# A GNN kernel on one core: the recurrence's constants and first PSUM columns set ahead of the input product's evictions, and an early scratch product on GpSimd

## What was changed

VectorE writes the constants before it waits for the first tile of the input product. It clears the first half's PSUM columns there too. The second half's are cleared between eviction 35 and eviction 36. ScalarE's sigmoid waits for the first signal only; its first copies wait for 28 evictions, those of the second half for the second signal, and its loop for all 36. GpSimd runs one product into a scratch column after its first all-reduce. The loop of the recurrence is as before.

```diff
@@ GpSimd
             pool.wait_ge(s("top_part"), 1)
             pool.partition_all_reduce(wmax[:, 7:8], wmax[:, 6:7], P, bass.bass_isa.ReduceOp.max).then_inc(s("top_all"), 1)
+            pool.tensor_tensor(pool_warm[:], minus_half[:], minus_half[:], ALU.mult)
@@ ScalarE
             act.wait_ge(s("gru_init"), 1)
             nc.scalar.activation(warm[:], scl[:, 1:2], ACT.Sigmoid)
+            act.wait_ge(s("pre_stored"), 28)
...
             put(0, 0, 2).then_inc(s("gru_put_nz0"), 1)
+            act.wait_ge(s("gru_init"), 2)
             for g in (0, 2, 1):
                 put(0, 1, g).then_inc(s(f"gru_put_{'rzn'[g]}1"), 1)
+            act.wait_ge(s("pre_stored"), 36)
             with act.Fori(0, N // 2) as i:
@@ VectorE: the loop of 36 evictions moves from here to behind empty_sums(0)
-            dve.wait_ge(s("pre_stored"), 36)
             link(v.memset(h16[:], 0.0))
...
             link(v.memset(signs[:, 0:4:2], -1.0))
-            for c in range(2):
+
+            def empty_sums(c):
+
                 link(v.memset(psum[:, 4 * c:4 * c + 3, 0:8], 0.0))
                 link(v.tensor_copy(psum[:, 4 * c + 2, 2:8:4], bhhc[:, 8 + 2 * c:10 + 2 * c]))
-            dve.sem_inc(s("gru_init"), 1)
+                dve.sem_inc(s("gru_init"), 1)
+
+            empty_sums(0)
+
+            dve.wait_ge(s("adj_out"), 16)
+            dve.wait_ge(s("invdeg_out"), 16)
+            i = 0
+            for g in range(3):
...
+                        i += 1
+                        if i == 35:
+                            dve.wait_ge(s("pre_stored"), 35)
+                            empty_sums(1)
+
             for c in range(2):
                 dve.sem_inc(s(f"gru_high{c}"), 1)
                 dve.sem_inc(s(f"gru_low{c}"), 1)
```

More of the change, by code:

```diff
@@ L173, in layout @@
         warm = sb("warm", [P, 1])
+        pool_warm = sb("pool_warm", [P, 1])
         agg_scale = sb("agg_scale", [P, NT])
@@ L1039, in _ @@
             link(v.memset(signs[:, 0:4:2], -1.0))
-            for c in range(2):
+            def empty_sums(c):
                 link(v.memset(psum[:, 4 * c:4 * c + 3, 0:8], 0.0))
                 link(v.tensor_copy(psum[:, 4 * c + 2, 2:8:4], bhhc[:, 8 + 2 * c:10 + 2 * c]))
-            dve.sem_inc(s("gru_init"), 1)
+                dve.sem_inc(s("gru_init"), 1)
[4 more added lines that the diff above has]
+            for g in range(3):
+                for j in range(KT):
+                    for n0, n1 in NCH:
+                        dve.wait_ge(s("pre_done"), i + 1)
+                        q = (j // 2) * 6 + g * 2 + j % 2
+                        v.tensor_scalar(pi_v[:, n0:n1, q], psum[:, 4 + i % 4, 0:n1 - n0], -1.0 if g == 1 else 1.0,
+                                        pbias[:, 4 * g + j:4 * g + j + 1], ALU.mult, ALU.add).then_inc(s("pre_stored"), 1)
+                        i += 1
+                        if i == 35:
+                            dve.wait_ge(s("pre_stored"), 35)
+                            empty_sums(1)
             for c in range(2):
```

## The program it belongs to

```python
h = relu(gcn_conv(x, edge_index, W1, b1, N))
h = relu(gcn_conv(h, edge_index, W2, b2, N))
pre_i = h @ W_ih.T + b_ih                      # the input product, 1250 x 1536
def step(h, pi):                               # the recurrence, 1250 steps
    ph = h @ W_hh.T + b_hh
    r = sigmoid(pi[:H] + ph[:H])
    z = sigmoid(pi[H:2*H] + ph[H:2*H])
    n = tanh(pi[2*H:] + r * ph[2*H:])
    return (1 - z) * n + z * h
x = layernorm(x + scan(step, 0, pre_i) @ W_fc + b_fc)
# then a GCN layer with batch norm, a mixture of SAGE experts, and a weighted sum over edges
```

## Where the time went without the edit

| what | value |
|---|---|
| median of three runs | 4949.38 us |
| the three runs | 4938.89, 4949.38, 4949.66 us |
| the profiled execution's own time | 4938.18 us |
| its span in the trace | 4936.1 us |
| busy PE, share of the span | 98% |
| busy DVE, ACT, POOL | 59%, 40%, 17% |
| share of L507 (the recurrence's matmuls) in the chain that ended last | 65% |
| granted TensorE clock, mean of the core | 0.992 |
| start of the first and of the last scan of L1051 | 617.6 and 3809.6 us |

### Profiler output for the unedited kernel

The page is one execution under the profiler, slowest core; times in us unless marked ns, Lnnn a source line. Parts: engine busy times, 40 slices in busy tenths (PEclk is TensorE's granted clock), DMA queues, the critical chain, the costliest instruction groups (busy, mean ns, idle before and its releaser), DMA issues.

```text
span 4936.1 us, 336038 instructions
## 1 busy us (share of the span) xinstructions
PE 4848.5 (98%) x131770; PEld 4189.5 (85%) x131771; DVE 2896.4 (59%) x16568; ACT 1965.2 (40%) x15397; POOL 841.9 (17%) x5073
## 2 busy tenths in 40 slices
PE   8999999999999999999999999999999999999989
PEld 7865599999999999999999999999999445555554
DVE  8733366666666666666666666666666614544551
ACT  0111055555555555555555555555554002122110
POOL 0000022222222222222222222222222000000000
PEclk9999999999999999999999999999999999999989
DMA  2022200000000000000000000000000100011111
GB/s 71 24 75 85 88 5 0 0 0 0 0 0 0 0 0 0 0 0 0 0 0 0 0 0 0 0 0 0 0 0 18 42 17 20 18 37 37 37 41 39
DMA packets 33945, 81.07 MB, mean 16 GB/s; under 512 B 1609, under 2 KB 8099, under 8 KB 33873
## 3 DMA queue, kind: packets, MB, share of 16 engines
q1 hardware_dynamic: 33873, 80.03, 4.5%
HBM read 58.08 MB, written 21.95 MB: 16 GB/s over the span
## 4 chain that ended last, share of the span: by engine, by line
PE 92%; DVE 4%; issue 2%; DVEq 1%; ACT 0%; POOL 0%; POOLq 0%; ACTq 0%
PE psum L507 65%; PE psum L579 8%; PE psum L370 5%; PE psum L591 4%; PE psum L358 4%; PE psum L488 2%; PE psum L565 2%; PE psum L655 2%; DVE r L926 1%; DVE r L921 1%; DVE r L919 1%; PE psum L431 0%; PE psum L470 0%; DVEq L921 0%; DVEq L913 0%
## 5 line engine op out<-in xcount | busy, mean ns | idle before, releaser
L507 PE MATMUL psum<-h,r 128*128 128x16 f16 (+1 forms) x80000 | 3005.5, 181 | 8.7 <-ACT psum L745 4.5
L507 PEld LDWEIGHTS psum<-h,r 128*128 128x128 f16 x80000 | 2637.8, 96 | 9.5 <-DVEq L1045 5.2
L507 PE MATMUL psum<-h,hn 128*128 128x16 f16 (+1 forms) x40000 | 2124.2, 177 | 0.0
L507 PEld LDWEIGHTS psum<-h,hn 128*128 128x128 f16 x40000 | 1592.4, 96 | 0.0
L1051 DVE TENSOR_TENSOR_SCAN psum<-mul_rz,psum 128x6 f32<-128x6 f32 x5000 | 853.9, 171 | 534.5 <-PE psum L507 485.4
L745 ACT COPY psum<-big 128x2 f32 (+1 forms) x7506 | 1002.9, 163 | 0.0
L320 POOL TENSOR_TENSOR upd_add<-upd,signs 128x4 f32<-128x4 f32 x2500 | 499.3, 200 | 2535.0 <-DVE upd L1070 1775.7
L758 ACT ACTIVATE mul_n<-psum 128x2 f32<-128x2 f32 x2500 | 433.3, 173 | 1120.0 <-DVE psum L1051 1120.0
L1070 DVE TENSOR_TENSOR_SCAN upd<-upd_mul,upd_add 128x8 f32<-128x8 f32 x2500 | 417.2, 167 | 301.1 <-ACT upd_mul L763 301.1
L767 ACT ACTIVATE upd_add<-psum 128x2 f32<-128x2 f32 x2500 | 433.1, 173 | 297.4 <-DVE psum L1057 297.4
L1066 DVE TENSOR_TENSOR_SCAN h<-upd_mul,upd_add 128x8 f16<-128x8 f32 x2500 | 424.7, 170 | 169.6 <-POOL upd_add L320 4.5
(11 more groups left out here) (232 smaller groups left out, 2578.0 us busy)
## 6 DMA issues: line engine op xcount, KB each, us to landing
ws<-in_Wl SPq DMA_DIRECT2D x9, 1024.0 KB, 5.4
ws<-in_Wr SPq DMA_DIRECT2D x9, 1024.0 KB, 7.6
edge_counts<-adj SPq DMA_DIRECT2D x5, 1220.7 KB
edge_weights<-big SPq DMA_DIRECT2D x1, 6103.5 KB
adj_rows<-big SPq DMA_DIRECT2D x1, 6103.5 KB
adj<-adj_rows SPq DMA_DIRECT2D x1, 6103.5 KB
big<-edge_counts SPq DMA_DIRECT2D x1, 6103.5 KB
adj<-edge_weights SPq DMA_DIRECT2D x1, 6103.5 KB
```

Of the source, the lines that this page charges most:

```text
L507: m = mm(places, whh16[g][:, part, 2 * kc + k, (2 * c + j) * P:(2 * c + j + 1) * P], state.unsqueeze(1).broadcast_to([P, COPIES, 2 - part] ...
```

## Measured

The kernel needs nearly the same time, 0.27% less.

The kernel with the change took 4930.28 us, the median of seven runs (4927.32 to 4938.86), against 4947.78 us for seven runs of the kernel before (4938.12 to 4949.66). The ratio is 0.9973, with a 95% interval of 0.9963 to 0.9984. The profiled execution of the kernel after happened to be its longest: 4938.86 us, beside 4938.18 us for the profiled one of before. So the two spans say nothing of the gain, and the stretches have to be compared one by one. The lowest of the seven runs fell from 4938.12 to 4927.32 us and the highest from 4949.66 to 4938.86, both by 10.80 us; the median fell by more, 17.5 us, because it lies near the top of the runs before and near the bottom of those after.

What follows compares the result with a forecast made beforehand. The hand-over into the recurrence was taken to lie on the only chain, so savings reach the end: 3.4 + 4.5 = 7.9 us, 4949.4 - 7.9 = 4941.5 us. It said 4940 us, range 4928 to 4946.

Steps and rivals of the forecast that it cites:

- The second term of its sum: Second recurrence step: a scratch product moves GpSimd's slow first product to when nobody waits, worth about 4.5 us.
- the first: Hand-over from input product to recurrence: taking the constants off the chain saves 3.3 to 3.5 us, summed as 3.4.
- the first hole: Between input product and recurrence: TensorE stands still 4.50 us; 1.0 to 1.2 us stay for the last eviction and signals.
- The second hole: Second recurrence step: VectorE waits 4.52 us for GpSimd's first loop product, put down to the switch between all-reduce and product.
- The rival for the other side: Recurrence's 1250 steps settle into another engine phase, 20 ns more each, adding 25 us, about 4966 us; chance of slower 0.05.

Runs made afterwards that it cites:

- the new order alone: The whole change without GpSimd's scratch product; median of ten runs 4940.36 us, ratio 0.9988 against the kernel before.

## Looking back

### Why the prediction was right, and where it was short

The forecast was 4940 us, in a range of 4928 to 4946. The measured median is 4930.28 us, against 4947.78 us for the kernel before, in the range and in its lower part. The forecast shift of the kernel was 7.9 us; in the traces it is 10.27 us; by the medians it is 17.5 us. The second term of its sum was right, the first was too small by 1 us, a third was missing, and that the median came out at 4930 and not some us higher is in part luck.

**The main cause.** The change closes two holes between the input product and the recurrence and so keeps TensorE at full clock. From the start of the last eviction to the end of the recurrence the kernel takes 3188.59 us instead of 3198.86. Of these 10.27 us, 4.37 come from the constants and first copies that no longer stand between the last eviction and the first step; 4.5 come from GpSimd, whose first loop product used to come 6.88 us after its data and now comes 0.10 us after it; about 1.4 us are left for the clock, which was at half behind each hole. The runs add up to the same sum: the scratch product alone shortens this stretch by 5.12 us, matmuls that fill the first hole by 0.78 us more, and the new order, which closes that hole, by 4.37 us more.

**The first hole: right in kind, mis-sized.** The prediction took the last eviction and its signals to stay on the chain with 1.0 to 1.2 us of TensorE's 4.50 us of idle time, and so forecast a gain of 3.4 us; it is 4.37. What is left is 0.09 us from that eviction's start, because TensorE does not wait for its end: the signal that follows it on VectorE, at 612.0 us, releases TensorE at 612.06, while the eviction runs from 611.97 to 612.92. The constants were taken in by VectorE's idle time at the start of the product, as forecast: the product takes 101.05 us before and after.

**The second hole: right.** The prediction put it down to the switch from the all-reduce to ordinary instructions, from a stall of 5.71 us in the other direction. With the scratch product behind the all-reduce alone, VectorE's wait of 4.52 us is gone and the stretch is 5.12 us shorter; with the same product ahead of the all-reduce the wait stays, at 4.70 us. The traces show two instructions named MODIFY_POOL_CONFIG ahead of the product that pays, in the loop at 618.9 us before and behind the all-reduce at 469.1 us after, and 6.7 us pass from them to the product in both kernels. The Trainium skill, "GPSIMD Engine Reference", section 2.1, says that the first call of newly loaded code on this engine pays about 6 us with no instruction in the profile to show for it. The traces agree in kind: idle time of 6.68 and 6.92 us between the all-reduce and the scratch product, shown only as issue. That these us are the loading of code, and not another part of the switch, no trace here shows.

**A term that was not in the sum: the clock.** The trace of before had the granted clock at 0.50 from 616 to 620 us and again from 626 to 630, behind the two holes, and the prediction did not read it. Filling the first hole with matmuls whose result nobody reads, without closing it, kept the clock at 1.00 and gave 0.78 us. A further 0.6 us, by which the scratch product alone gave more than VectorE's wait of 4.52 us, is put down to the clock behind the second hole; no run isolated it. The Trainium skill, "TensorE: Matmul & The Clock Gate", section "What's actually happening", says that the clock falls to half when TensorE has been idle and rises when it is busy; the traces agree, with 0.50 behind TensorE's 4.50 us of idle time and 1.00 where the hole was filled.

**The terms were added as if independent.** That is right for the whole change, but not for the parts. With the new order alone, the second hole grew from 4.52 to 7.21 us, mostly since GpSimd's switch then met two weight loads of 1 MB: with these loads issued later the wait was 5.62 us. Of the 1.1 us that are left, 0.5 is VectorE being ready sooner at full clock, and 0.6 stays open. The order alone was worth only 2.50 us of the stretch, the scratch product alone 5.12 us, both together 10.27.

**The rival for the other side did not occur.** The prediction feared that the 1250 steps settle into another phase between the engines, 20 ns longer each. The step kept its length, 2.5499 us before and 2.5500 us after.

**From 10.3 to 17.5 us.** The part behind the recurrence, unchanged code, took between 1125.8 and 1136.8 us in the seven profiled executions, with TensorE's busy time longer by 11.5 us at a lower granted clock in one pair of them. So a median of seven runs can lie some us off. The lowest of the seven runs and the highest both fell by 10.80 us, near the 10.27 us of the traces; only the median fell by more. The shift of 10.27 us is a ratio of 0.9979, inside the measured interval of 0.9963 to 0.9984. That the other 7 us are this spread and not a gain is argued from these numbers; no run isolated it. The prediction allowed for it by the 10.8 us between the three runs of before.

### What to carry to other kernels

Before a long recurrence, look at the hand-over: what does not need the last result (constants, cleared columns, tables, the first copies) can be set while the stage before still runs, if the engine that sets it has idle time there. GpSimd, after an all-reduce, paid 6.7 us at its next ordinary instruction; where a trace shows such a stall, issue an ordinary instruction when nobody waits, behind the special operation and not ahead of it. Closing one hole can lengthen the next, here by moving it into a burst of DMA, so time the parts together as well as alone, and compare stretches of the traces when the gain is smaller than the spread of the runs.

### What the runs showed of the hardware that was not expected

- GpSimd's way back from the all-reduce, from the second MODIFY_POOL_CONFIG to the product behind it, took 6.7 to 6.9 us without DMA traffic or at the end of a burst, and 8.9 us where 2 MB of loads filled the DMA engines (614.14 to 623.00); 7.3 us with these loads moved away (614.83 to 622.10).
- The two MODIFY_POOL_CONFIG instructions for this way back stood inside the loop before and ran 1250 times in all, and yet only the first pass paid for them: the later steps are as long as without them (2.5499 and 2.5500 us).
- With the same product ahead of the all-reduce, the step took 2.5460 us, 4 ns less than in the other kernels, which adds up to 4.8 us over the recurrence; the cause is open.
